# A new order for the tail of a memory stage, a second slot for paired searches, squares moved to GpSimd, and a last stage without its loop

**Trace summary.** How to read it: one execution, slowest core, us unless ns; L and a number is a source line. 1 busy time by engine, 2 the same in 40 slices (tenths; PEclk the granted TensorE clock), 3 DMA queues, 4 the chain that set the end, 5 groups by cost and what they waited for, 6 DMA issues and landing times. The chain is left out here.

```text
span 1265.7 us, 26288 instructions
## 1 busy us (share of the span) xinstructions
PE 1116.0 (88%) x7841; PEld 571.7 (45%) x7841; DVE 964.4 (76%) x1859; ACT 711.9 (56%) x1338; POOL 146.1 (12%) x254
## 2 busy tenths in 40 slices
PE   4899898999775767999998999999999989999843
PEld 2788787888454543233332333332333323333232
DVE  3623654646546665899997999998999979999855
ACT  1434342452212310788886888867888868888600
POOL 2221141410101101000000000000000000000052
PEclk8898998999767786899998999998999989999966
DMA  4030103022161262432243045322422421353201
GB/s 128 2 108 1 35 1 55 23 39 24 31 84 50 41 78 35 38 32 24 28 39 39 11 33 40 28 25 31 35 26 22 39 42 13 29 39 32 47 2 33
DMA packets 189167, 46.28 MB, mean 37 GB/s; under 512 B 172374, under 2 KB 185846, under 8 KB 189028
## 3 DMA queue, kind: packets, MB, share of 16 engines
q1 hardware_dynamic: 189028, 44.53, 27.9%
HBM read 37.45 MB, written 7.05 MB: 35 GB/s over the span
## 5 line engine op out<-in xcount | busy, mean ns | idle before, releaser
L1728 DVE TENSOR_REDUCE mxp<-ps 128x1 f32<-128x512 f32 x1048 | 654.9, 682 | 31.0 <-PE ps L1589 30.4
L1710 ACT ACTIVATE prob<-ps 128x512 f32<-128x512 f32 x1024 | 532.2, 603 | 118.1 <-PE ps L1610 118.0
L1652 PE MATMUL ps<-prob,vh 128*32 128x512 f32 x2048 | 275.6, 610 | 0.0
L1589 PE MATMUL ps<-kb,qb 64*128 64x512 bf16 x524 | 204.7, 391 | 7.9 <-issue 7.5
L1589 PE MATMUL ps<-ks,qs 64*128 64x512 bf16 x524 | 204.8, 391 | 0.4 <-DVE mxp L1728 0.4
L1604 PE MATMUL ps<-qs,ks 64*128 64x512 bf16 x514 | 198.8, 387 | 7.1 <-ACT prob L1710 7.1
L1609 PE MATMUL ps<-qs,ks 33*128 33x512 bf16 x514 | 196.8, 383 | 0.0
L1610 PE MATMUL ps<-qb,kb 33*128 33x512 bf16 x514 | 196.8, 383 | 0.0
L1603 PE MATMUL ps<-qb,kb 64*128 64x512 bf16 x514 | 195.6, 381 | 0.0
L1589 PEld LDWEIGHTS ps<-kb,qb 64*128 64x128 bf16 x524 | 48.8, 93 | 257.0 <-DVE mxp L1728 211.9
L1194 ACT COPY lv<-ps 128x512 f32<-128x512 f32 (+1 forms) x96 | 52.6, 550 | 77.3 <-PE ps L601 77.3
(11 more groups left out here) (277 smaller groups left out, 1354.6 us busy)
## 6 DMA issues: line engine op xcount, KB each, us to landing
qb<-qk_parts SPq DMA_DIRECT2D x162, 32.0 KB
kb<-qk_parts SPq DMA_DIRECT2D x162, 32.0 KB
qs<-qk_parts SPq DMA_DIRECT2D x162, 32.0 KB
ks<-qk_parts SPq DMA_DIRECT2D x162, 32.0 KB
toeplitz<-rel_table SPq DMA_DIRECT2D x16, 320.0 KB, 5.2
qk_parts<-qkparts SPq DMA_DIRECT2D x16, 192.0 KB, 3.0
w1e<-in_ffn_w SPq DMA_DIRECT2D x8, 176.0 KB, 2.7
w3e<-in_ffn_w SPq DMA_DIRECT2D x8, 176.0 KB, 2.7
```

What stands on the lines that cost most here:

```text
L1589: return mm(ps[:, bank, :], queries[buf][rows, f * P:(f + 1) * P], keys[buf][rows, k0:k0 + 512], start=True, stop=True)
L1652: ins = mm(ps[32 * n:32 * n + VW, OB, :], vh[:, j, kt, :], prob[:, v % RING, n, :], start=(v % HV == 0), stop=(v % HV == HV - 1))
L1710: nc.scalar.activation(prob[:, u // QUAD % RING, u % QUAD, :], ps[:, EB + (j * NU + u) % ER, :], ACT.Exp).then_inc(*act_s.ends(f"e{j}.{u}"))
L1728: return v.tensor_reduce(mxp[:, h % 2, f, k:k + 1], ps[:, bank, :], AX.X, ALU.max)
```

**Old kernel.**

| what | value |
|---|---|
| median of 3 executions | 1259.35 us (1257.52 to 1266.01) |
| the profiled execution | 1267.45 us, span 1265.7 us |
| busy share of the span | PE 88%, DVE 76%, ACT 56%, POOL 12% |
| mean granted TensorE clock, whole span | 0.908 of full speed |
| 350 to 490 us, the tail of the memory stage | PE busy 98.3 us of 140, DVE 81.5 us of 140 |
| granted clock in these 14 stretches of 10 us | mean 0.73, from 0.50 to 1.00 |
| last maximum of a search pair ends / first VectorE work of the attention stage | 483.2 us / 493.08 us |
| 530 to 570 us, inside the attention stage | PE busy 10.0 of each 10 us, clock 1.00 |
| 1200 to 1260 us, output stage | in no stretch of 10 us is PE busy over 5.5 us |

**Reference program.**

```python
def gate(x):                       # _L1_ffn_ref, x is the normed stream
    def ternary_linear(x, w):      # w_q: weights rounded to -1, 0, 1
        rms = sqrt(sum(x * x, axis=-1)) / sqrt(d)
        return (x / (rms + 1e-8)) @ w_q.T
    h = gelu(ternary_linear(x, w_up))          # 128 -> 512
    return silu(ternary_linear(h, w_down))     # needs sum(h * h) per token

def attention(x, ...):             # _L1_attn_ref
    att = softmax(q @ k.T)                     # the kernel subtracts each row's maximum
    att_out = (att + relative_bias) @ v        # relative_bias @ v is computed apart
    a = layer_normalize(att_out @ Wo.T + bo + x)
    return layer_normalize((a @ W1.T + b1) @ W2.T + b2 + a)

x = x + memory(norm(x)) * silu(experts(norm(x)))
x = x + attention(norm(x)) * gate(norm(x))
```

**Patch.** Four things are changed. The order of the tail is written out as a string of letters: c is the next piece of the memory chain, g of the gate, b of the bias products, p the next search pair. The 115 pieces are the same; the last piece of the chain is now the 80th (it was the 73rd), and the list ends on g p p g b p b. Search pairs have two pairs of PSUM banks in turn, banks 2 and 3 and banks 4 and 5, so that a pair waits for the pair two before it; banks 4 and 5 also serve the projections of the chain, and waits for those are added. The 16 squares of the gate's inner values go from VectorE to GpSimd, the 12 sums of them stay on VectorE. SyncE issues the loads of bias tables and the stores in the order of the new list. In the output stage the loop of two passes over two groups becomes straight code over four groups, with the buffers four groups deep, two PSUM banks for each group, and the first sum on GpSimd ahead of the wait for the loaded bias rows.

```diff
@@ -99,34 +99,22 @@
 GATES = ("mean", "unit1", "turn", "up0", "up1", "up2", "up3", "square", "sum", "down", "gate")
 
 
+TAIL = ("cgbcgcccgcgcpccgpgcggpbcpgppgbgbbgcgpgpbggpcgppcgbbgppgcpggg"
+        "cpbgpbgppgcpgpgpggccgpbpgbbbgbgggpbgpgpgpggbpbgpgppgbpb")
+
+
 def tail_order():
 
     chain = []
     for k in range(5):
-        chain += [[(f"out{8+k}", NG - 2)] if k < 3 else [], [("chain", NG - 1, 1, k)]]
-    chain = [a + b for a, b in zip(chain[::2], chain[1::2])] + [[(f"out{k}", NG - 1)] for k in range(11)]
+        chain += [(f"out{8+k}", NG - 2)] if k < 3 else []
+        chain.append(("chain", NG - 1, 1, k))
+    chain += [(f"out{k}", NG - 1) for k in range(11)]
     gates = [("gates", g, n) for g in range(NG) for n in range(len(GATES))]
     biases = [piece for g in range(NG) for piece in [("flip", g)] + [("bias", g, i) for i in range(GT)]]
     peaks = [("peak", n) for n in range(PEAKS)]
-    order = []
-
-    def take(pieces, count):
-
-        for _ in range(min(count, len(pieces))):
-            order.append(pieces.pop(0))
-
-    for n, pieces in enumerate(chain):
-        order += pieces
-        take(gates, 1)
-        take(biases, n * 5 // 8 - (n - 1) * 5 // 8)
-        take(gates, min(1 if n else 2, max(len(gates) - len(GATES), 0)))
-        take(peaks, 1 if n else 0)
-    while gates or biases or peaks:
-        take(gates, 1)
-        take(biases, 1)
-        take(peaks, 2)
-
-    return [("tail",)] + order
+    pieces = dict(c=iter(chain), g=iter(gates), b=iter(biases), p=iter(peaks))
+    return [("tail",)] + [next(pieces[kind]) for kind in TAIL]
...
@@ -349,9 +337,9 @@
 
     GATE_STEPS = {
         "mean": {"dve": ["xsq", "ssx"], "pool": ["rm0", "rm1"]}, "unit1": {"dve": ["rx", "xq"]}, "turn": {"pe": ["xqT"], "dve": ["xqT"]},
-        "up0": {"pe": ["up0"], "act": ["up0"]}, "up1": {"pe": ["up1"], "act": ["up1"], "dve": ["sq0"]},
-        "up2": {"pe": ["up2"], "act": ["up2"], "dve": ["sq1", "add1"]}, "up3": {"pe": ["up3"], "act": ["up3"], "dve": ["sq2", "add2"]},
-        "square": {"dve": ["sq3", "add3"]}, "sum": {"pe": ["sum"], "dve": ["sum"], "pool": ["rd0", "rd1"]},
+        "up0": {"pe": ["up0"], "act": ["up0"]}, "up1": {"pe": ["up1"], "act": ["up1"], "pool": ["sq0"]},
+        "up2": {"pe": ["up2"], "act": ["up2"], "pool": ["sq1"], "dve": ["add1"]}, "up3": {"pe": ["up3"], "act": ["up3"], "pool": ["sq2"], "dve": ["add2"]},
+        "square": {"pool": ["sq3"], "dve": ["add3"]}, "sum": {"pe": ["sum"], "dve": ["sum"], "pool": ["rd0", "rd1"]},
         "down": {"pe": ["gdown"], "dve": ["rd"]}, "gate": {"act": ["gate"]}}
...
-    GATE, BIAS, PEAK = banks[0], banks[6], ps[:, 2:4, :]
+    GATE, BIAS, PEAK = banks[0], banks[6], (ps[:, 2:4, :], ps[:, 4:6, :])
...
         for twin in (False, True):
             load_rows(sp, keep, 1, 1, twin, keep["qk_loaded"][1])
-        for n in range(SLOTS, SLOTS + GT):
-            load_toeplitz(n)
-        store_parts(3)
-        store_values(3)
-        for n in range(SLOTS + GT, NT):
-            load_toeplitz(n)
-        for g in range(NG):
-            store_biased(g)
+        for piece, *at in ORDER[ORDER.index(("tail",)):]:
+            if (piece, *at) == ("out10", NG - 1):
+                store_values(NG - 1)
+                store_parts(NG - 1)
+            elif piece == "bias":
+                g, i = at
+                if g * GT + i + SLOTS < NT:
+                    load_toeplitz(g * GT + i + SLOTS)
+                if i == GT - 1:
+                    store_biased(g)
         sp.wait_ge(ones_placed, 128)
...
+                if g == NG - 1:
+                    at_out9 = ORDER.index(("out9", g))
+                    hold(pe, held, *dve_m.at(f"pk{max(n for n in range(1, PEAKS, 2) if ORDER.index(('peak', n)) < at_out9)}"))
                 mm(PA[:], w["l1"][:, 0, :], xn1T[:], start=True, stop=True).then_inc(*pe_m.ends(f"q{g}"))
...
             if n == 0:
                 pe.wait_ge(peak_loaded, ROW_LOADS[False])
-            else:
-                pe.wait_ge(*dve_m.at(f"pk{n-1}"))
+            if n >= 2:
+                pe.wait_ge(*dve_m.at(f"pk{n-2}"))
+            if n % 2:
+                last = NG - 1 if ORDER.index(("peak", n)) > ORDER.index(("out10", NG - 1)) else NG - 2
+                hold(pe, held, *dve_m.at(f"ss{NG-1}.3"))
+                hold(pe, held, *act_m.at(f"k{last}"))
+                hold(pe, held, *dve_m.at(f"v{last}"))
             for half_ in range(2):
                 k0 = pair * 1024 + half_ * 512
-                ins = mm(PEAK[:, half_, :], keep["qb"][0][0:ROWS, f * P:(f + 1) * P], keep["kb"][0][0:ROWS, k0:k0 + 512], start=True, stop=True)
+                ins = mm(PEAK[n % 2][:, half_, :], keep["qb"][0][0:ROWS, f * P:(f + 1) * P], keep["kb"][0][0:ROWS, k0:k0 + 512], start=True, stop=True)
             ins.then_inc(*pe_m.ends(f"pk{n}"))
 
...
             if piece in ("up1", "up2", "up3", "square"):
                 k = 3 if piece == "square" else int(piece[2:]) - 1
-                dve.wait_ge(*act_m.at(f"up{k}{g}"))
-                v.tensor_tensor(gsq[:, k, :], gT[:, k, :], gT[:, k, :], ALU.mult).then_inc(*dve_m.ends(f"sq{k}{g}"))
                 if k:
-                    own(f"sq{k}{g}")
+                    if k > 1:
+                        own(f"add{k-1}{g}")
+                    dve.wait_ge(*pool_m.at(f"sq{k}{g}"))
                     v.tensor_tensor(gsq[:, 0, :], gsq[:, 0, :], gsq[:, k, :], ALU.add).then_inc(*dve_m.ends(f"add{k}{g}"))
             if piece == "sum":
...
             dve.wait_ge(*pe_m.at(f"pk{n}"))
-            v.tensor_reduce(keep["mxp"][:, 0, f, pair:pair + 1], PEAK.rearrange("p a t -> p (a t)"), AX.X, ALU.max).then_inc(*dve_m.ends(f"pk{n}"))
+            v.tensor_reduce(keep["mxp"][:, 0, f, pair:pair + 1], PEAK[n % 2].rearrange("p a t -> p (a t)"), AX.X, ALU.max).then_inc(*dve_m.ends(f"pk{n}"))
...
+            if piece in ("up1", "up2", "up3", "square"):
+                k = 3 if piece == "square" else int(piece[2:]) - 1
+                settled(act_m, f"up{k}{g}")
+                if g and k == 0:
+                    settled(pe_m, f"sum{g-1}")
+                elif g:
+                    settled(dve_m, f"add{k}{g-1}")
+                p_.tensor_tensor(gsq[:, k, :], gT[:, k, :], gT[:, k, :], ALU.mult).then_inc(*pool_m.ends(f"sq{k}{g}"))
             if piece == "sum":
...
-    R4, GR = range(GT), range(2)
-    NTURN = NG // 2
+    R4, GR = range(GT), range(NG)
     b1c = sb("b1c", [P, 1], F32)
     rows = sb("rows", [P, 2, D], F32)
-    attc = sb("attc", [P, 2, GT, D], F32)
-    attT = sb("attT", [P, 2, GW], F32)
-    xb = sb("xb", [P, 2, GT, D], F32)
-    y = sb("y", [P, 2, GT, D], F32)
-    stats = sb("stats", [P, 2, GT, 6], F32)
-    mv = sb("mv", [P, 2, GT, 2], F32)
-    rstd = sb("rstd", [P, 2, GT], F32)
-    ab = sb("ab", [P, 2, GT, D], F32)
-    abb = sb("abb", [P, 2, GT, D], F32)
-    abT = sb("abT", [P, 2, GW], F32)
-    hT = sb("h2T", [P, 2, GW], F32)
-    y2 = sb("y2", [P, 2, GT, D], F32)
-    s2 = sb("s2", [P, 2, GT, D], F32)
-    res = sb("res", [P, 2, GT, D], F32)
-    loaded, out_stored, held = sem("loaded"), [sem(f"out_stored{q}") for q in range(2)], sem("held")
+    attc = sb("attc", [P, NG, GT, D], F32)
+    attT = sb("attT", [P, NG, GW], F32)
+    xb = sb("xb", [P, NG, GT, D], F32)
+    y = sb("y", [P, NG, GT, D], F32)
+    stats = sb("stats", [P, NG, GT, 6], F32)
+    mv = sb("mv", [P, NG, GT, 2], F32)
+    rstd = sb("rstd", [P, NG, GT], F32)
+    ab = sb("ab", [P, NG, GT, D], F32)
+    abb = sb("abb", [P, NG, GT, D], F32)
+    hT = sb("h2T", [P, NG, GW], F32)
+    abT, y2, s2, res = attT, y, ab, attc
+    loaded, out_stored = sem("loaded"), [sem(f"out_stored{q}") for q in GR]
 
     both = lambda *names: [f"{n}{q}" for n in names for q in GR]
-    pe_s = Steps(sem("pe"), both("attT", "wo", "abT", "h", "ff"))
-    dve_s = Steps(sem("dve"), both("attT", "y", "stats", "mv", "ab", "y2", "stats_", "mv_", "s2", "sg", "res"))
-    act_s = Steps(sem("act"), both("abT", "h"))
-    pool_s = Steps(sem("pool"), both("attc", "xb", "rstd", "abb", "rstd_"))
+    pe_s = Marks(sem("pe"), both("attT", "wo", "abT", "h", "ff"))
+    dve_s = Marks(sem("dve"), both("attT", "y", "stats", "mv", "ab", "y2", "stats_", "mv_", "s2", "sg", "res"))
+    act_s = Marks(sem("act"), both("abT", "h"))
+    pool_s = Marks(sem("pool"), both("attc", "xb", "rstd", "abb", "rstd_"))
     loads = [(b1c[:], d["b1"].unsqueeze(1)), (rows[:, 0, :], d["bo"].partition_broadcast(P)), (rows[:, 1, :], d["b2"].partition_broadcast(P))]
 
-    att_bank, proj_bank, turn_bank, hidden_bank = banks[0:2], banks[2:4], banks[4:6], banks[6:8]
+    att_bank, proj_bank = banks[0::2], banks[1::2]
+    turn_bank, hidden_bank = att_bank, att_bank
     block = ctx.enter_context(nc.Block())
 
     @block.sync
@@ -1872,134 +1875,119 @@
             sp.dma_start(dst, s, allow_slow_non_contiguous=True).then_inc(loaded, 16)
 
         for q in GR:
-            sp.sem_inc(out_stored[q], 16)
-        with sp.Fori(0, NTURN) as m:
```

(156 more changed lines are left out.)

5 lines of the change are left out of this document (removed).

**Estimate beforehand.** PE standing in its list behind other engines was taken to bound the tail. Tail 18 us plus output stage 10 us made 28 of 1259.35 us; less a few for steps moving onto PE: 1233 us, 8 in 10 within 1215 to 1249.

**Effect.** Run time went down by 5.9%.

The changed kernel took 1187.09 us (median of 4 executions, 1185.49 to 1189.39), beside 1260.68 us before: 73.6 us less, a ratio of 0.9414 with a 95% interval of 0.9376 to 0.9451. The forecast was 1233 us within 1215 to 1249: the direction was right, but the gain was 2.8 times the 26 us that were forecast.

A forecast was written before the change was run, and what follows sets the result against it.

The forecast's parts named there:

- the tail: End of the memory stage, read as 350 to 490 us: no engine full, PE waiting behind other engines; 18 us gain forecast.
- the output stage: Path from 1200.08 to 1261.56 us: loaded rows leave it, second pass's latencies paid once; 50 us instead of 61.5, gain 10 us.
- the second slot: Tail of the memory stage: takes away most of PE's 16.8 us wait for the previous search pair's maximum; gain 10 us.
- the moved squares: Tail: moving 16 squares of 683 ns relieves DVE of 10.9 us; slower on GpSimd, hidden only by interleaving; gain 4 us.
- the shorter gap ahead of the attention stage: End of the tail: a list ending on bias products shortens the 9.8 us gap before DVE's attention work by about 4 us.
- PE's busy time: Tail, 350 to 490 us: PE busy 98.3 us of 140 at a mean granted clock of 0.73, so not full.
- The way to the other side: Tail grows by 15 us through list-order waits and eats the output stage's gain, about 1264 us; chance of slower 0.04.

**Why the forecast had the direction but not the size.**

**The main cause.** The kernel became 73.6 us faster mainly because of the new list of the tail: putting back only the old list made the changed kernel 43 us slower (1230.47 us). Of the rest, the second slot and the moved squares give 14 us (1204.06 us with both undone) and the output stage 16 us by the traces. All engines work through one list in order, so a piece of the memory's last chain waits on each engine for everything that stands ahead of it there. Before, the ninth piece of the chain stood 27th in the list, and its result, the chain's first step of output, came 48.8 us into the tail; in the new list it stands 15th, and the result comes after 21.4 us. The work of PE and then of VectorE around the chain's last links before the change shows it (start, length, what; in brackets the idle time ahead and who ended it):

```profile
346.92 1.46 PE L745 MATMUL ps<-ones,gsq 128*128 128x4 f32 x8 [3.84 <-DVE gsq L1063]
348.24 1.01 PE L785 MATMUL ps<-kb,qb 72*128 72x512 bf16 x2
349.18 0.69 PE L659 MATMUL ps<-state,aqT 64*128 64x64 f32 x2
...
351.65 0.69 PE L674 MATMUL ps<-src,kd 128*64 128x64 f32 x4
352.27 6.36 PE L751 MATMUL ps<-w_down,gT 128*128 128x128 f32 x32
...
360.22 1.23 DVE L1089 TENSOR_REDUCE mxp<-ps 128x1 f32<-128x1024 f32 x1 [7.29 <-PE ps L785]
361.36 0.41 DVE L970 TENSOR_TENSOR psm<-src 128x256 f32<-128x256 f32 x1
```

The link at 349.18 had its operands from VectorE at 345.5 us, but PE stood 3.84 us in a wait of the gate's sum (L745), then ran that sum and a search pair. Its result was copied by ScalarE at 352.0 us, but VectorE took it up at 361.36 only: ahead of it in the list stood the maximum of a search pair (360.22), and ahead of that pair, on PE, 32 gate products (L751, 6.36 us) and bias products. From the sum at 345.17 us to that step it took 16.2 us; after the change it takes 4.5 us (326.62 to 331.07).

Against the kernel with the old list and all else as changed (1230.47 us), moving only the nine pieces up made the result come 29 us sooner and the kernel 17 to 20 us faster (1213.49 us), and one more search pair behind each piece of the chain, as filling for its waits, made it 17 us slower (1247.04 us). So some 17 to 20 of the list's 43 us are shown to come from letting the chain's beginning go ahead. The other 23 to 26 us lie behind the chain's first result. With the new list, but the old slot and squares, the stretch from the end of the chain to the attention stage took 43.4 us instead of 67.0, with 11 search pairs in it instead of 18; which of the later moves did this no run parts, and that cause stays open.

**The step that failed: the list was priced by its end alone.** The forecast gave the new order 4 us for the shorter gap ahead of the attention stage and some of the 4 us of the squares. The gap did shrink by 4.8 us (9.78 to 4.97 us), but it is no measure of what is gained: with only the nine pieces moved up it was 0.34 us, and the last stretch was as long as with the old list (49.1 and 49.5 us). The order itself was worth 43 us, and the forecast's sum had no term for the chain: it summed up what PE waited for, not which result all later work hung on.

**The tail was read too short.** The forecast took it from 350 to 490 us. VectorE ends the last level of the memory at 315.5 us, so the tail was 178 us long, and PE stood idle for 52 us of 175 in it. 27 of the 65 us by which the memory stage became shorter in the traces were gained up to the chain's first result, at 364.3 us before. Some 16 of them lie in the part that the forecast had not looked at: the same sum of VectorE ahead of the chain's last link began at 345.17 us before and 326.62 us after, 29.7 and 13.2 us into the tail.

**PE's busy time was taken as fixed.** The forecast read 98.3 us of busy PE at a mean clock of 0.73 and counted only waits. The same matmuls kept PE busy for 122.9 us before and 96.7 us after, at a mean granted clock of 0.73 and then 0.92 of 2.4 GHz; in the last 36 us of the new tail it is 1.00. What this is worth was not isolated. Two stretches before the change show the clock fall (columns: stretch, its length, then PE, PEld, DVE, ACT, POOL busy, PE clock, DMA share, GB/s):

```profile
385.00:390.00 5.00, 0.00 (x0) 0.00 (x0) 4.90 (x6) 0.09 (x1) 1.49 (x2) 0.83 0.36 131
390.00:395.00 5.00, 1.80 (x8) 1.78 (x8) 4.45 (x6) 0.00 (x0) 0.32 (x1) 0.50 0.00 0
```

PE does nothing for 5 us, and in the next 5 us it is granted the lower level, 1.2 GHz. In the last 36 us after the change, with PE busy 29.85 us of them, it has the upper one, 2.4 GHz. The Trainium skill, "TensorE: Matmul & The Clock Gate", section "HAM oscillation — how this bites in real kernels", tells of a kernel whose waits between bursts of matmuls throw the clock back each time; its example waits for DMA, here the waits are for VectorE, and the trace agrees with 0.73 against 0.92. Buying the clock did not pay here: spare matmuls in the waits of the old tail raised it from 0.77 to 0.92 in the last stretch and made the kernel 16 us slower than the kernel before (1278.12 us).

**The second slot was sized rightly, but it works at another place.** The forecast was 10 us, for PE's waits for the maximum of the search pair before; with a single slot put back the changed kernel lost 11 us (1200.52 us), and PE waited 13.3 us for maxima. The waits that the forecast had read, 16.8 us, lay but for 0.2 us in the old list's last stretch, behind the chain. In the new list the 11 us lie between the chain's first result and its end: that stretch took 64.8 us with one slot and 54.0 with two, the last one 41.0 and 39.1. The agreement in size is thus in part luck. Undoing the move of the squares cost about 5 us (1192.88 us) against the forecast's 4, but the intervals of the two ratios overlap, so this gain is not shown.

**The output stage was undersized.** The forecast was 10 us (a path of 50 us instead of 61.5, which would be 11.5), the traces show 16.3 us (66.6 to 50.3 us); the path that was put at 50 us takes 46. The mechanism was right: the loaded rows are off the path, the latencies of a pass are paid once. What the forecast had not seen is that the first pass was slowed by the second: eight normalizing steps of VectorE took 5.98 us there, while GpSimd already made the next pass's sums:

```profile
1227.72 5.98 DVE L1936 TENSOR_SCALAR out_s<-out_y,out_mv,out_rstd 128x128 f32<-128x128 f32 x8 [0.97 <-POOL out_rstd L2002]
1228.63 2.54 POOL L1987 TENSOR_TENSOR out_attc<-att_all,biased_all 128x512 f32 x2
...
1231.14 2.48 POOL L1992 TENSOR_TENSOR out_xb<-xn_all,out_rows 128x512 f32<-128x512 f32 x2
```

The same eight in the second pass, with no such sums beside them, took 2.1 us (1257.89 to 1260.03). In straight code those sums lie at the entry of the stage. Beside other sums of GpSimd the slowing stays: after the change the first 16 normalizing steps took 7.10 us and the last 16, without such sums, 4.22.

**The way to the other side** was that later chain pieces and slower squares make the engines wait in list order, for 15 us more. Waiting in list order was indeed what mattered, but the forecast looked at the wrong end of the chain. Of the chain's 19 pieces the third to the fourteenth stand earlier (the ninth 15th instead of 27th, the eleventh 24th instead of 36th), and the last five later (the last 80th instead of 73rd). With the new list alone the stretch between the chain's first result and its end did get longer, 70.4 us instead of 61.8; that is 9 us against the 54 us that it gained before and behind it, by the traces.

**What to carry to other kernels.**

Where in-order engines share one list, first find the chain of results that everything later hangs on and read how many foreign pieces stand between its links. Here nine pieces of the chain within 15 places instead of 27 gave 17 to 20 us, and one more search pair behind each piece cost 17. Price a new order by when the chain's results come, from the stage's real start, and not by the sum of one engine's waits. Ask where in the list a second buffer will work: here it was worth 11 us between the chain's later pieces. And do not hold PE's busy time fixed when its idle time is to shrink: here it fell from 122.9 to 96.7 us, as the granted clock rose from 0.73 to 0.92.

**What the hardware showed that was not expected.**

VectorE and GpSimd slow each other in the new tail, as in the output stage before. A scan over 640 elements, which takes 1.49 us a little later (404.19 us), took 3.12 us while GpSimd ran two instructions of its own, one of which took 2.19 us and before the change 1.01:

```profile
391.93 2.13 POOL L1377 TENSOR_TENSOR qkparts<-qkf,qkparts 128x1024 bf16<-128x1024 f32 x1 [4.09 <-DVE mxp L1087]
392.29 3.12 DVE L1079 TENSOR_TENSOR_SCAN vsum<-inside,vpad 128x640 f32<-128x640 f32 x1 [0.41 <-ACT vpad L1280]
394.02 2.19 POOL L1397 TENSOR_TENSOR rmd<-ssd,phalf 128x4 f32<-128x4 f32 x1
```

The Trainium skill, "SBUF — State Buffer", section "Who interferes with whom", says that a VectorE instruction with two SBUF inputs contends with a GpSimd instruction that reads SBUF, and that for one such as `tensor_scalar`, in a mode that uses both port pairs, whichever of it and GpSimd issues first keeps the shared ports for its whole instruction while the other waits. The scan has two SBUF inputs, and the traces agree with both cases: 3.12 against 1.49 us here, 5.98 against 2.1 us for the eight normalizing steps in the output stage before. The four steps that end the chain's first step of output show it across runs: 1.69 us in the changed kernel, where a square of GpSimd starts at 333.46 us inside them, and 0.87 us with the squares back on VectorE and GpSimd idle. That port sharing is the cause was not isolated by a run.
